# Scores and row maxima of attention as four products of 32 stationary columns each

### What does this kernel compute?

```python
q, k, v = heads(layernorm(x) @ Wq.T + bq), heads(ctx @ Wk.T + bk), heads(ctx @ Wv.T + bv)
scores = einsum('bhqw,bhkw->bhqk', q, k) / sqrt(32) - 10000.0 * (1.0 - mask)
x = x + tanh(g_xattn) * einsum('bhqk,bhkw->bhqw', softmax(scores), v)
# feed-forward, on h = layernorm(x)
quant_mask = argmax(einsum('bl,lxy->bxy', h @ m1, m2) + mb, axis=-1)
mid  = h against the chosen column of w1 of each of 32 groups
x = x + tanh(g_ffn) * (relu(mid) against the chosen rows of w2 + b2)
```

### What was edited?

Each product of a score and of a row maximum is written as four products into the four quarters of 32 partitions of the same bank. Each has 32 of the 128 stationary columns and the whole moving operand; the last one carries the semaphore. Waits, rings and order stay as they are.

```diff
+        def by_columns(bank, left, right):
+
+            for at in range(0, P, W):
+                last = pe.matmul(bank[at:at + W], left(slice(at, at + W)), right, start=True, stop=True)
+            return last
+
         def slot(n):
...
             _, _, c, h, s = LATER[n]
-            pe.matmul(bank, Q[0:ONE_ROW, g, h, s * P:(s + 1) * P], K[0:ONE_ROW, h, c, g, :],
-                      start=True, stop=True).then_inc(slot_filled, 1)
+            by_columns(bank, lambda cols: Q[0:ONE_ROW, g, h, s * P + cols.start:s * P + cols.stop], K[0:ONE_ROW, h, c, g, :]
+                       ).then_inc(slot_filled, 1)
 
         def scores(u, q):
...
-            pe.matmul(banks[:, score_bank(n), :], K[0:ROWS, h, j // ST, g, j % ST * P:(j % ST + 1) * P], Q[0:ROWS, g, h, :],
-                      start=True, stop=True).then_inc(scores_ready, 1)
+            at = j % ST * P
+            by_columns(banks[:, score_bank(n), :], lambda cols: K[0:ROWS, h, j // ST, g, at + cols.start:at + cols.stop],
+                       Q[0:ROWS, g, h, :]).then_inc(scores_ready, 1)
```

### Where does the old version spend its time?

How to read it: one execution, slowest core, us unless ns; L and a number is a source line. 1 busy time by engine, 2 the same in 40 slices (tenths; PEclk the granted TensorE clock), 3 DMA queues, 4 the chain that set the end, 5 groups by cost and what they waited for, 6 DMA issues and landing times.

```text
span 422.5 us, 5969 instructions; the slowest of 8 cores (418.3 to 422.5 us)
## 1 busy us (share of the span) xinstructions
PE 399.1 (94%) x2127; PEld 144.4 (34%) x2127; DVE 335.9 (80%) x652; ACT 211.8 (50%) x370; POOL 246.6 (58%) x125
## 2 busy tenths in 40 slices
PE   0979999999999999999999999999999998899996
PEld 0434334343342222222222222222255443445443
DVE  1845899999889988888898888677668999697841
ACT  3364244734438766676777667799951211101100
POOL 1062387998766989998989899797870000101000
PEclk9989999999999999999999999999999999999999
DMA  7999999989985800510006000143000232223230
GB/s 201 255 262 177 257 186 320 318 269 316 344 265 171 256 7 1 156 44 0 2 1 201 0 2 0 52 123 128 0 27 0 41 60 50 57 50 70 50 76 26
DMA packets 41262, 50.91 MB, mean 121 GB/s; under 512 B 20096, under 2 KB 29968, under 8 KB 40976
## 3 DMA queue, kind: packets, MB, share of 16 engines
q1 hardware_dynamic: 36624, 33.75, 31.6%
q0 software_dynamic: 4608, 16.78, 12.5%
HBM read 29.11 MB, written 9.44 MB: 91 GB/s over the span
## 4 chain that ended last, share of the span: by engine, by line
PE 76%; DVE 14%; DMA 4%; issue 3%; ACT 2%; SPq 0%; ACTq 0%; DVEq 0%
PE banks L1054 15%; PE banks L1041 13%; PE banks L145 10%; PE banks L147 10%; PE banks L146 10%; PE banks L1017 8%; PE banks L1060 4%; PE banks L679 3%; PE banks L630 2%; DVE maxima L940 2%; DMA arena<-in_WkT 2%; DMA arena<-in_WqT 2%; DVE arena L1390 2%; DVE arena L1384 1%; DVE peak L1382 1%
## 5 line engine op out<-in xcount | busy, mean ns | idle before, releaser
L907 ACT ACTIVATE arena<-banks 128x512 f32<-128x512 f32 x256 | 134.8, 600 | 43.9 <-PE banks L1041 41.5
L940 DVE TENSOR_REDUCE maxima<-banks 128x1 f32<-128x512 f32 x144 | 93.3, 686 | 17.5 <-PE banks L1017 16.7
L1041 PE MATMUL banks<-Q_stack,K_stack 98*128 98x512 f16 x256 | 84.1, 382 | 0.2
L521 DVE CUSTOM_DVE_ANT_0 banks<-banks,arena 128x512 f32<-128x512 f32 x112 | 73.9, 721 | 5.9 <-PE banks L679 5.8
L1054 PE MATMUL banks<-arena,V 128*32 128x512 f32 x512 | 69.0, 604 | 0.6 <-ACT arena L893 0.6
L858 POOL TENSOR_TENSOR arena<-arena 128x1536 f32<-128x1536 f32 (+1 forms) x16 | 50.9, 3179 | 17.9 <-ACT arena L907 17.9
L1223 POOL TENSOR_TENSOR V<-V,arena 128x512 f32<-128x512 f32 x4 | 5.1, 1268 | 92.3 <-PE banks L147 92.3
L1017 PE MATMUL banks<-K_stack,Q_stack 97*128 97x512 f16 x144 | 55.2, 383 | 2.3 <-DVE maxima L940 1.1
L958 DVE TENSOR_TENSOR banks<-banks,arena 128x512 f32<-128x512 f32 (+1 forms) x59 | 48.2, 817 | 10.0 <-ACT arena L907 9.6
L1041 PEld LDWEIGHTS banks<-Q_stack,K_stack 98*128 98x128 f16 x256 | 22.7, 97 | 87.1 <-ACT arena L907 70.0
L863 POOL TENSOR_TENSOR arena<-arena 128x1536 f32<-128x1536 f32 (+1 forms) x16 | 50.9, 3180 | 2.3
(11 more groups left out here) (141 smaller groups left out, 516.5 us busy)
## 6 DMA issues: line engine op xcount, KB each, us to landing
arena<-in_w POOLq DMA_DIRECT2D x16, 512.0 KB, 10.3
w_spilled<-arena POOLq DMA_DIRECT2D x16, 512.0 KB, 8.8
K_stack<-w_spilled SPq DMA_DIRECT2D x6, 1024.0 KB, 7.4
arena<-in_ctxT SPq DMA_DIRECT2D x8, 512.0 KB, 9.9
K_stack<-arena SPq DMA_DIRECT2D x32, 128.0 KB, 7.3
K_stack<-V SPq DMA_DIRECT2D x16, 128.0 KB, 6.5
arena<-w_spilled SPq DMA_DIRECT2D x2, 1024.0 KB, 11.0
arena<-in_WkT SPq DMA_DIRECT2D x2, 512.0 KB, 7.2
```

The lines of the kernel that those rows point to most:

```text
L521: dve.tensor_tensor_reduce(out=bank, in0=bank, in1=mask_b[:, c * N:(c + 1) * N], scale=1.0, scalar=LOWEST, op0=ALU.add, op1=ALU.max, accum ...
L907: act.activation(probs[u % 2, jj][:, h, :], banks[:, score_bank(SCORES * u + q), :], ACT.Exp).then_inc(exp_done, 1)
L940: dve.tensor_reduce(maxima[:, g, column:column + 1], bank, AX_X, ALU.max).then_inc(slot_free, 1)
L1041: pe.matmul(banks[:, score_bank(n), :], K[0:ROWS, h, j // ST, g, j % ST * P:(j % ST + 1) * P], Q[0:ROWS, g, h, :], start=True, stop=True). ...
```

### What were the times without the change?

| | before |
|---|---|
| median of 3 runs, slowest core | 423.33 us |
| profiled execution: its own time | 424.29 us |
| profiled execution: span in the trace | 422.5 us |
| TensorE busy, matmul instructions | 399.1 us (94%), 2127 |
| VectorE busy | 335.9 us (80%) |
| GpSimd busy | 246.6 us (58%) |
| ScalarE busy | 211.8 us (50%) |
| scores L1041, 256 products | 84.1 us busy, 382 ns mean of one |
| row maxima's products L1017, 144 products | 55.2 us busy, 383 ns mean of one |
| values L1054, 512 instructions | 69.0 us busy, 604 ns mean of one |
| denominators L1060, 106 instructions | 18.0 us busy, 604 ns mean of one |

### What was predicted before the run?

TensorE was taken to bound attention, with other engines soon cutting off its gain. Some 6 us in the first 24 units and some 2 in the last group, less a little for longer ping-pong, gave 416 us; range 410 to 424.5.

### Faster or slower?

New time over old: 0.971, so faster.

The changed kernel takes 410.7 us (median of 4 runs, 408.94 to 411.5) against 422.92 us before (median of 4). The ratio is 0.971, with a 95% interval of 0.9682 to 0.9739: 12.2 us less, or 2.9%. The profiled execution took 411.5 us, with a span of 409.7 us. The median span of a core fell from 419.5 to 406.2 us on the first four cores and from 418.7 to 405.9 on the other four, so it isn't a matter of the core shown.

The account below looks back on a forecast made before the run.

Parts of the forecast that it names:

- VectorE's cap: In half units with three maxima, VectorE's need of 2.6 us against TensorE's 2.7 was to limit the gain to 0.1 us.
- The change of width costs 0.22 us a pass, 17.6 us in all.: On TensorE around each pass: 0.10 us from 128 to 32 columns, 0.12 back; 80 passes make 17.6 us.
- The estimate of the values' own time in four lanes, 0.88 us: Eight values' instructions on TensorE, at two columns' time each in four parallel lanes, were estimated at 0.88 us.
- Four float16 lanes run side by side, a score stays at 0.22 us.: On TensorE, four float16 products of 32 columns were to overlap as values' lanes do, keeping a score at 0.22 us.
- The rival in which lanes don't overlap or weight loads don't hide: 400 TensorE products each take 0.05 us more, 20 us against 17.6 saved; about 427 us; slower was given 0.18.
- Most of the 17.6 us isn't on the path: In the first 24 units other engines were to cut off most of TensorE's saving, leaving some 6 us.
- 0.4 beside denominators: Beside denominators, where VectorE has room, up to 0.4 us was to be won.
- 0.6 in two units, some 6 us in the first 24: The gain in attention's first 24 units: about 0.6 us for every two units, some 6 us in all.
- VectorE's 2.6 us: VectorE's need in a half unit with three maxima: 1.94 us for the three and about 0.7 for a sum.
- GpSimd is busy for 50.4 of 55 us: In attention, from 205 to 260 us, GpSimd was named among the engines that soon cut off a gain of TensorE.
- Some 2 us in the last group, where ScalarE is nearly full.: In attention's last group, with ScalarE busy for 43.4 of 50 us, the gain was to be some 2 us.

### Why was the prediction right, and which step of it was off?

The kernel went from 422.9 to 410.7 us (ratio 0.971, 0.9682 to 0.9739), 12.2 us faster; forecast were 416 us, some 7 to 8 us faster, and a range of 410 to 424.5. The time came out inside the range, but only 0.7 us above its lower end: the direction and the mechanism of the saving held, and one term, VectorE's cap, was sized wrong.

**The main cause.** In this kernel TensorE loses about 0.11 us each time a product has another column width than the one before it. Scores and maxima were 128 wide, values and denominators 32, so each of about 80 passes (a pass is the eight instructions of values or denominators that stand between the scores) cost one change in and one out. With all of them 32 wide both are gone: from the last product to the values 0.22 us instead of 0.32, from the values to the next score 0.86 instead of 1.00. It is the change of width and not the smaller product that counts. With two products of 64 columns the steps were 0.33 and 1.00 us again and the kernel took 425.97 us, 0.6% over the one before. With only the scores 32 wide there were more changes, between scores and maxima, and it took 432.15 us in its one run.

**"The change of width costs 0.22 us a pass, 17.6 us in all."** Held, slightly low: 0.24 us, so about 19 us for 80 passes. The estimate of the values' own time in four lanes, 0.88 us, was measured as 0.86.

**"Four float16 lanes run side by side, a score stays at 0.22 us."** Held: starts are 0.22 us apart. The rival in which lanes don't overlap or weight loads don't hide, at 427 us, did not happen. (Its own terms, 20 us more and 17.6 less, give 425.7.)

**"Most of the 17.6 us isn't on the path, as VectorE needs 2.6 us in a half unit with three maxima; 0.1 us is won there, 0.4 beside denominators, 0.6 in two units, some 6 us in the first 24."** This is the step that was off. The start of attention and the two full stretches with maxima gave 10.7 us and not 6. A half unit with three maxima won 0.21 us, twice the forecast: passes of values stand 2.71 us apart before (227.01 to 229.72) and 2.50 after (208.89 to 211.39). Beside denominators it won 0.47 (3.72 to 3.25).

```profile
227.01 1.07 PE L1054 MATMUL banks<-arena,V 128*32 128x512 f32 x8
...
229.72 1.06 PE L1054 MATMUL banks<-arena,V 128*32 128x512 f32 x8
```

The term that was mis-sized is VectorE's 2.6 us. It was added up from the lengths in the timeline, 1.94 us for three maxima and 0.7 for a sum. But back to back VectorE's instructions start 0.60 us apart though each is shown 0.69 us long, and in the changed kernel it gets from one sum over three maxima to the next sum in 2.39 us (184.36 to 186.75):

```profile
184.36 0.69 DVE L958 TENSOR_TENSOR banks<-banks,arena 128x512 f32<-128x512 f32 x1
184.95 1.88 DVE L940 TENSOR_REDUCE maxima<-banks 128x1 f32<-128x512 f32 x3
186.75 0.69 DVE L958 TENSOR_TENSOR banks<-banks,arena 128x512 f32<-128x512 f32 x1
```

That is less than the 2.50 us that TensorE needs, so VectorE was no cap there. With 8.3 us more of its time put into the changed kernel, the kernel took 411.2 us, no different from 410.7. The two full stretches have some 25 passes each, which is 12 us of TensorE's own saving, and 10.0 came through. What kept the other 2 us was not tested; TensorE stands idle for VectorE's maxima for 1.7 us in all there, six times, and had done so for 0.6 us before. There is also a slip in the sum: twelve times 0.6 us is 7.2 and not 6.

**"GpSimd is busy for 50.4 of 55 us", named and then left out of the sum.** It turned out to be the next limit, though not what held the two stretches. Before the change it waited there 9.8 us in all for exponentials; now it runs back to back:

```profile
200.59 3.49 POOL L858 TENSOR_TENSOR arena<-arena 128x1536 f32<-128x1536 f32 x1
204.22 3.48 POOL L863 TENSOR_TENSOR arena<-arena 128x1536 f32<-128x1536 f32 x1
207.85 3.46 POOL L868 TENSOR_TENSOR arena<-arena 128x1536 f32<-128x1536 f32 x1
211.27 3.47 POOL L858 TENSOR_TENSOR arena<-arena 128x1536 f32<-128x1536 f32 x1
```

Each addition starts within 0.2 us of the end of the last, so GpSimd falls behind, but in the two stretches no engine waits for it. Only in the last group do others wait for it: ScalarE twice, for 0.9 us in all, and TensorE before its denominators. How little room was left is shown by runs with 7.2 us of extra additions on GpSimd: they cost about 6 us after the change, with 19 us of ScalarE's waits for GpSimd, and 0.8 us, within the noise, before it. So a further saving of TensorE would probably meet GpSimd first; no run tried one.

**"Some 2 us in the last group, where ScalarE is nearly full."** Held: 2.5 us, 43.5 to 41.0. ScalarE starts its next sixteen exponentials (two units) after 8.95 us before the change and after 8.25 behind it, and its pause between them shrank from 0.79 to 0.29 us. So it is ScalarE's own work that bounds most of this group now:

```profile
290.84 8.16 ACT L907 ACTIVATE arena<-banks 128x512 f32<-128x512 f32 x16 [0.79 <-PE banks L1041]
299.79 8.16 ACT L907 ACTIVATE arena<-banks 128x512 f32<-128x512 f32 x16 [0.79 <-PE banks L1041]
```

```profile
278.90 7.96 ACT L907 ACTIVATE arena<-banks 128x512 f32<-128x512 f32 x16 [0.29 <-PE banks L1004]
287.15 7.96 ACT L907 ACTIVATE arena<-banks 128x512 f32<-128x512 f32 x16 [0.29 <-PE banks L1004]
```

GpSimd's lag seems to have taken another 0.5 us: from the last shift's store to the load of the feed-forward's bias the changed kernel took 36.5 us, and 35.9 in the two runs in which ScalarE never waited for GpSimd, the one with more VectorE work and the one with only the scores 32 wide (medians of the eight cores).

**What the chain of waits said.** For one stretch, 143 us to the shift's store, by line, before and after:

```profile
by line: PE banks L1054 31.1%; PE banks L1041 28.2%; PE banks L1017 23.1%; PE banks L1060 7.9%; DVE maxima L940 6.6%; issue 1.2%; DVE banks L955 1.0%; DVE arena L965 1.0%; PE banks L1014 0.4%
```

```profile
by line: DVE maxima L940 31.5%; PE banks L1004 30.3%; PE banks L1061 14.5%; DVE banks L958 11.1%; issue 5.7%; PE banks L1067 4.6%; DVE banks L955 1.0%; DVE arena L965 1.0%; PE banks L1020 0.6%; DVE neg_max L944 0.1%
```

Before, 90% is TensorE's. After, VectorE has 45%, TensorE 50% and GpSimd none. That agrees with the waits, as no engine waited for GpSimd there; but the chain was followed back from the shift, which is made of VectorE's maxima, and it does not say how much room an engine on it has: VectorE is first on it, and 8.3 us more of its work changed nothing in the whole. Cut at the end of attention instead, the last stretch of the same trace (258.58 to 299.6 us) names GpSimd first:

```profile
by line: POOL arena L858 23.3%; POOL arena L863 17.5%; POOL arena L868 16.4%; issue 15.1%; ACT arena L907 13.2%; PE banks L1067 6.6%; PE banks L1061 4.2%; PE banks L1004 2.2%; ACT arena L928 1.5%; ACTq L906 0.2%; POOLq L862 0.1%; POOLq L867
```

Where several engines are nearly full, the chain takes whichever came last at each step, and it depends on the point that it is followed back from. Added work shows how much room an engine has.

### What carries over to other kernels?

Where products of different column width alternate on TensorE, count the changes of width and read the distance between starts across one: here it was 0.11 us each, and giving all the same width was free, as four lanes of 32 columns ran as fast as one product of 128. Do it for all of them or none, as a half-done change adds switches. When estimating how much of a saving arrives, take what the other engines need from the distance between the starts of their instructions and not from their lengths: here 2.39 us and not 2.6, which turned a cap into none. Then look at the idle time of each nearly full engine over the whole stretch: an engine whose waiting is used up, as GpSimd's 9.8 us were here, falls behind into its buffers first and costs time only where they run out. That the two stretches became just 10.0 us shorter is near those 9.8 us by coincidence, as nothing waited for GpSimd in them.

### What did the runs show of the hardware?

A VectorE addition with both operands in SBUF, 128x256 float32, took 401 ns at its shortest but 3.1 us in the mean when GpSimd was adding float32 in SBUF beside it; one that started at 204.06 us ended 0.28 us behind GpSimd's, which had started first. With 23 of them the kernel took 491 us instead of 411, a part of which is TensorE's granted clock, 0.83 to 0.88 in those stretches instead of 1.00. The Trainium skill, page SBUF — State Buffer, section "SBUF: two separate sides", says that the two engines share a port pair as an exclusive lock, held for a whole instruction, also for a VectorE operation with two SBUF inputs against a GpSimd operation that reads SBUF. The trace agrees with it here. Of VectorE's instructions back to back, with an operand in PSUM and 512 elements each, the next starts 0.60 us after the last, though each is shown 0.69 us long. A VectorE reduction out of PSUM of the same 256 elements took 414 ns in the mean beside the same GpSimd work, and the kernel's own sums, with one operand in PSUM, stay at 0.69 us.
